# Eight products that nothing reads, on TensorE beside the selection and the first normalisation of a two-layer transformer kernel

**Profiler page.** One profiled execution on the slowest core, in us unless ns is written; L12 is line 12 of the kernel. 1 busy time (PEld: TensorE's weight loads), 2 busy tenths in 40 slices (PEclk: granted clock), 3 DMA queues, 4 the chain that ended last, 5 costly groups with the idle time before them and its releaser, 6 DMA issues.

```text
span 573.0 us, 9742 instructions
## 1 busy us (share of the span) xinstructions
PE 516.2 (90%) x3250; PEld 439.5 (77%) x3250; DVE 410.5 (72%) x1095; ACT 267.6 (47%) x669; POOL 175.2 (31%) x253
## 2 busy tenths in 40 slices
PE   1898894996699999999999999999999998999994
PEld 0455552974489899899899899898899887889784
DVE  4599988487347677586677676676777875698773
ACT  1333330585256556566566566466566654213120
POOL 3556653135012122121121121211121211446555
PEclk9999998597699999999999999999999999999998
DMA  6410000000000000000000000000000000000000
GB/s 171 156 28 26 15 25 0 1 1 0 1 1 0 2 2 1 1 2 2 0 2 2 1 1 2 1 1 1 2 2 1 1 1 1 2 19 10 10 18 19
DMA packets 7055, 7.61 MB, mean 13 GB/s; under 512 B 1888, under 2 KB 5920, under 8 KB 7008
## 3 DMA queue, kind: packets, MB, share of 16 engines
q1 hardware_dynamic: 7008, 7.01, 4.0%
HBM read 5.96 MB, written 1.05 MB: 12 GB/s over the span
## 4 chain that ended last, share of the span: by engine, by line
PE 70%; DVE 19%; issue 5%; POOL 3%; ACT 2%; DMA 1%; SPq 0%; POOLq 0%; DVEq 0%; ACTq 0%
PE PS L1260 13%; PE PS L264 13%; PE PS L265 11%; PE PS L266 11%; PE PS L1216 5%; PE PS L1218 3%; PE PS L1081 2%; PE PS L1071 2%; DVE mid L679 2%; PE PS L1173 1%; DVE rank L774 1%; PE PS L1229 1%; PE PS L1052 1%; DVE top L773 1%; DVE early L897 1%
## 5 line engine op out<-in xcount | busy, mean ns | idle before, releaser
L390 POOL TENSOR_SCALAR_AFFINE_SELECT pT<-pT 128x256 f32<-128x256 f32 x128 | 49.0, 406 | 227.7 <-ACT pT L526 227.7
L538 ACT CAST q_hi<-PS 1x128 fp32r<-1x128 f32 x256 | 66.1, 258 | 100.7 <-PE PS L1229 98.4
L1260 PE MATMUL PS<-U,pT 128*128 128x129 f32 x768 | 96.3, 275 | 0.2 <-DVE X L845 0.2
L1260 PEld LDWEIGHTS PS<-U,pT 128*128 128x128 f32 x768 | 91.5, 193 | 0.4 <-issue 0.4
L845 DVE SCALAR_TENSOR_TENSOR X<-PS,rden,X 128x128 f32<-128x128 f32 x256 | 78.0, 346 | 4.7 <-DVE rden L839 0.2
L817 DVE TENSOR_TENSOR q_lo<-PS,q_hi 128x512 fp32r<-128x512 f32 x64 | 44.3, 692 | 41.3 <-ACT q_hi L517 40.7
L828 DVE TENSOR_REDUCE negm<-PS 128x2 f32<-128x512 f32 x64 | 44.3, 693 | 38.6 <-PE PS L1218 38.5
L526 ACT ACTIVATE pT<-PS 128x768 f32<-128x768 f32 x64 | 51.9, 812 | 24.4 <-PE PS L266 24.1
L1216 PE MATMUL PS<-x_hi,q_hi 128*128 128x256 f32 (+1 forms) x256 | 47.7, 298 | 0.0
L264 PE MATMUL PS<-q_lo,x_hi 128*128 128x512 f32 (+1 forms) x128 | 44.0, 344 | 0.5 <-ACT q_hi L538 0.5
L266 PE MATMUL PS<-q_hi,x_hi 128*128 128x512 f32 (+1 forms) x128 | 43.4, 339 | 0.0
(11 more groups left out here) (205 smaller groups left out, 1205.2 us busy)
## 6 DMA issues: line engine op xcount, KB each, us to landing
U<-in_wraw SPq DMA_DIRECT2D x4, 512.0 KB, 5.5
wstage<-in_wcut SPq DMA_DIRECT2D x16, 104.0 KB, 1.9
X<-in_x SPq DMA_DIRECT2D x4, 256.0 KB, 4.1
out<-X SPq DMA_DIRECT2D x8, 128.0 KB, 1.9
expand<-in_c_expand SPq DMA_DIRECT2D x1, 256.0 KB, 3.3
wqkv<-in_wqkv SPq DMA_DIRECT2D x1, 192.0 KB, 3.3
w1a<-in_w SPq DMA_DIRECT2D x1, 128.0 KB, 2.7
w2a<-in_w SPq DMA_DIRECT2D x1, 128.0 KB, 2.4
```

The costliest lines, as they stand in the source:

```text
L390: last = pool.affine_select(out=blk, in_=blk, compare_op=ALU.is_ge, fill=0.0, base=0, pattern=[[0, 2], [1, 128]], channel_multiplier=-1)
L538: last = act.copy(q_hi[0:1, k % RING, h, 128 * c:128 * c + 128], PS[row:row + 1, 1, 0:128])
L1260: last = pe.matmul(Y[:, h, c, :], pT[:, k % 2, o:o + 128], u129[:, p // 2 % RING, kt, 2 * (p % 2) + h, :], start=(kt == 0), stop=(kt == c))
```

**Starting point.**

| | before |
|---|---|
| time, median of 3 runs | 575.24 us (574.62 to 575.43) |
| the profiled execution's own time | 574.81 us |
| its span in the profile | 573.0 us |
| TensorE busy | 516.2 us, 90% of the span |
| VectorE busy | 410.5 us, 72% |
| ScalarE busy | 267.6 us, 47% |
| GpSimd busy | 175.2 us, 31% |
| TensorE's share of the chain that ended last | 70% |
| mean granted clock of TensorE | 0.961 |

**Task.**

```python
x = x + _L0_attn_ref(_layernorm(x), ...)      # linear attention, 16 heads of 8
x = x + _L0_ffn_ref(_layernorm(x), ...)       # 8 experts
x = x + _L1_attn_ref(_layernorm(x), ...)      # softmax attention, 16 heads of 64, causal in blocks
x = x + _L1_ffn_ref(_layernorm(x), ...)       # shared and routed SwiGLU
...
# _L0_ffn_ref
route = masked / denom * capacity
_, seq_ids = jax.lax.top_k(transpose(route, (2, 0, 1)), K)    # K = 128 of 256 tokens, per sequence and expert
h = gelu(einsum('ebkd,edh->ebkh', xg, W1) + b1)
o = einsum('ebkh,ehd->ebkd', h, W2) + b2
outs = zeros.at[flat_ids].add(o)
```

**Modification.** A function `keep_awake(count)` issues `count` float32 products of a 128x128 identity with 512 columns of `kvT` into bank 3 of `PS`. It is called with 5 ahead of the wait for the selection, and with 3 between `outputs0(0, 2)` and `turn_s3(0, 3)`. Nothing reads what they write; it signals no semaphore.

```diff
@@ -1156,6 +1156,12 @@
                 hidden0(i)
                 multiplied(i)
 
+            def keep_awake(count):
+
+                for _ in range(count):
+                    pe.matmul(PS[:, 3, :], ident[:], kvT[:, 0, 0:4, :].rearrange("p k a -> p (k a)"), start=True, stop=True)
+
+            keep_awake(5)
             pe.wait_ge(s["w_split"], NT)
             pe.wait_ge(s["s3_b2"], 2)
             pe.wait_ge(s["s2_sel"], 1)
@@ -1180,6 +1186,7 @@
 
             spread(0, 0)
             outputs0(0, 2)
+            keep_awake(3)
             turn_s3(0, 3)
             pe.wait_ge(s["s3_lo"], 1)
             pe.wait_ge(s["m_lo"], 8)
```

**After the run.** New time over old: 0.9947, so faster.

The changed kernel takes 571.9 us (median of 6 runs, 571.72 to 573.17) against 575.08 us before (6 runs, 574.45 to 576.49). The ratio is 0.9947, with a 95% interval of 0.9927 to 0.9966: faster by 0.5%. The profiled execution took 573.17 us, the longest of the six, with a span of 571.4 us and a mean granted clock of 0.972, where the other five had 0.976.

A forecast was written before the change was run, and what follows sets the result against it. The path was taken to alternate between VectorE and TensorE, with TensorE's work behind the waits slowed by its clock. Savings of 4.8 us, less about 1.0 for a remaining fall, left 3.8: 571.4 us, range 570.0 to 574.0.

The forecast's parts named there:

- The products fit in the waits: Before the selection's end and the normalised sequence 0: five products take 4.4 to 4.6 of 4.74 us, three about 2.7 of 3.00.
- The first products and outputs of sequence 0: TensorE's 3.51 us of work behind the first wait, at clock 0.50: full clock saves half, 1.7 us.
- The turn: Transposition of the normalised sequence 0, behind the second wait: 0.69 us before, full clock saves 0.3 us.
- The two projections: Only part on the chain of TensorE's later 4.42 us at clock 0.50; full clock saves 1.4 us.
- The stretch at 0.50 at the start of the attention: TensorE's 3.40 us stretch at clock 0.52 as attention starts: full clock would save 1.4 us.
- one fall that was expected to remain: Idle gaps at the attention's start keep one clock fall, taking about 1.0 us off the sum.
- The rest of the kernel: Where TensorE sets the pace, after the attention's start: moves forward whole by the 3.8 us left.
- The strongest way to the other side: Clock falls before the three products; they take 5.3 us in 3.00, delaying 2.3; end 577.5 us; chance of slower 0.05.

**Why the prediction was right.**

The main cause of the gain is TensorE's clock: the added products keep it at the full 2.4 GHz through two waits, where it used to fall to 1.2 GHz in the first and was still there in the second, and TensorE's work behind the waits runs at up to twice the pace. From the start of `spread`, the first work behind the first wait, to the second time that the attention transposes its scores' maxima, the kernel before took 24.16 us and the changed one 21.04, 3.12 us less, against 3.2 us between the measured medians (575.08 and 571.9). Products of only 8 columns, which kept TensorE busy for 3.97 us of the first wait and 2.99 of the second, did not hold the clock: it fell to 0.50 in the first and stayed there in the second, and the time had a ratio of 0.9991 (0.9973 to 1.0009).

- **The products fit in the waits.** Forecast: 4.4 to 4.6 us of 4.74, and 2.7 of 3.00. Measured: 4.56 and 2.74 us, and TensorE still waited 0.26 and 0.42 us behind them. Halving the price of the same number of columns at 1.2 GHz was right, though rounded down: 3.76 us for 1,024 columns make 0.94 us for 512 at the full clock and 4.7 for five, not 4.4 to 4.6. The measured 0.91 us apiece left a little more room.
- **The first products and outputs of sequence 0, forecast 1.7 us.** From the start of spread to VectorE's addition (L789) it was 4.40 us before and 2.87 after: 1.5 us.
- **The turn, which transposes the normalised sequence 0, forecast 0.3 us.** From its start to the first projection 1.70 us became 1.45: 0.25 us. The normalisation ahead of it, which is work of VectorE and GpSimd, stayed the same (2.96 and 2.97 us).
- **The two projections, forecast 1.4 us.** From the first projection to the cast of the second's result 4.77 us became 3.42: 1.35 us. TensorE's other work of that stretch ran beside the casts and subtractions and gave nothing, as the prediction had it.
- **The stretch at 0.50 at the start of the attention, forecast 1.4 us, less 1.0 for one fall that was expected to remain.** This is the term that was mis-sized. A fall remained in both traces of the changed kernel (154.1 to 157.5 us in the first), and from the cast of the second projection to the second turn of the maxima the kernel takes 10.33 us before and 10.33 after: nothing was gained, where 0.4 was left standing. A fall that remains costs all of its price, so the 1.4 should have gone whole. The prediction named the right place and its low share of busy time (1.92 of 3.40 us), but that share does not settle the matter: in one execution with the five products alone it was 1.92 of 3.40 us again and the clock stayed up. That the fall is worth what was priced is shown by two traces without it: with a ninth product in the idle 1.16 us the way to the second turn was 1.57 us shorter than in the changed kernel, and from the start of the second projection to the second turn it was 9.79 us there and 9.80 with the five products alone, against 11.34 with the fall. Whether the ninth product held the clock or the execution was a lucky one is open, for it took 571.57 us against 571.9 and 571.38.
- **The sum.** 1.5 + 0.25 + 1.35 = 3.1 us against a forecast of 3.8, the difference being the 0.4 above, 0.2 at the first outputs and 0.1 in the other two. The rest of the kernel moved forward whole: 396.69 us from the second turn to an idle gap in the last layer before, 396.66 after.
- **The measured gain depends on the series.** The 3.1 us of the traces and the 3.2 between the medians agree so well in part by luck. Timed once more, the changed kernel took 571.38 us and the kernel before 576.18 (17 runs, 574.15 to 578.29), 4.8 us more; the forecast of 3.8 lies between. The only trace of the kernel before is of an execution of 574.81 us, below both medians, and what the slower ones lost was not traced. The trace with the products of 8 columns shows one way in which time can be lost: there the clock stayed at 0.50 from 137.0 to 160.8 us without a break, and the same stretch took 24.98 us.
- **The strongest way to the other side, three products at 1.2 GHz that overrun by 2.3 us.** It did not happen, since the five held the clock. Nor did it happen without them: in the execution traced with the three alone the clock rose in the middle of them, they took 3.51 us and not 5.3, and the kernel took 573.77 us (ratio 0.996), 574.7 in the longest of ten runs. The prediction took the clock as fixed for as long as the products ran, but it can rise while they run.

How the gain divides between the five products and the three is open. With the five alone the stretch was 22.73 us in one execution and 20.16 in another, against 21.04 in both traces of all eight, and the times were 572.57 us against 571.38 with overlapping intervals (ratios 0.9934 to 0.9973 and 0.9897 to 0.9948).

**What to carry to other kernels.**

Where TensorE waits for some microseconds on a serial chain of other engines and the granted clock falls in the wait, price the work behind the wait at half, but count only what lies on the chain: here 3.1 us. Try to fill such a wait with products of many columns that end just before it does; that TensorE is busy is not enough (here five and three of 512 columns held the clock, 13 and 7 of 8 columns did not). Then look where the clock still falls, for a start-up phase full of gaps can keep a fall of its own: here it did, for 1.6 us. And take more than one trace: two executions of one kernel differed by 2.6 us over this stretch.

**What the runs showed of the hardware.**

- Busy is not the same as the full clock. TensorE was busy for 1.97 of 2.00 us (137 to 139 us) with products of 8 columns and its clock stood at 0.50; with products of 512 columns it was busy for all of the same time at 1.00.
- Where the clock falls differs between executions of one kernel: at 144.9 us in one and at 145.7 in another for the kernel with five products, and at 155.2 us or not at all at the attention's start. In the changed kernel a fall in the gap before 557 us appeared in one trace and not in the other, and cost 1.2 us. The runs of the kernel before, timed beside the repeated ones, differ in the clock too: four at a mean clock of 0.964 to 0.967 took 574.15 to 574.4 us, three at 0.956 took 577.4 to 578.29. The mean does not tell all, for at 0.961 they took 574.69 to 576.53. The Trainium skill, page "TensorE: Matmul & The Clock Gate", section on the HAM clock gate, says that the activity window behind the clock is free-running and is not reset when a kernel starts, so that the moment of a change varies. The traces agree that it varies (144.9 and 145.7 us for the same fall); what makes it vary, no run here shows.
- The clock can rise while products of 512 columns run: the three alone began at 143.35 us at 0.50, right behind 2.7 us of work, and from 145.0 us on the clock was at 1.00. In the kernel before, idle from 143.6 us, it was still at 0.50 from 148.3 to 152.9. With products of 8 columns in the same place TensorE was busy for 2.96 of 3.00 us (144 to 147 us) and the clock stayed at 0.50.
